# Moving transposes and key sums of a hybrid attention/FFN kernel from TensorE and GpSimd to DMAs

## Chip, core and metric

One NeuronCore of a Trainium2 chip. The metric is device time in microseconds (us) of one execution of the program, as the median of several runs; lower is better. The engines are named as in the profile: PE (TensorE), PEld (its weight loads), DVE (VectorE), ACT (ScalarE), POOL (GpSimd), SP (SyncE, which here only issues DMAs).

## What is computed

Input x is [4, 2048, 256] in float32: 4 sequences of 2048 tokens with 256 features. Four residual layers follow each other:

```
x = x + attn_a(layernorm(x))   # decaying state per head, a scan over the 2048 tokens;
                               # then RMS norm and a 256x256 projection
x = x + ffn(layernorm(x))      # base W (256x256) + a router over 4 low-rank experts (ranks 1, 2, 4, 8);
                               # only the top expert counts, weighted by its softmax
x = x + attn_b(layernorm(x))   # 16 heads of 64; "sequence" is the first axis of length 4, so each of
                               # the 2048 positions attends over 4 keys
x = x + ffn(layernorm(x))      # the same FFN weights
```

attn_b: `qkv = LN(x) @ w_qkv.T`, scores over the 4 keys times 1/16, softmax, weighted sum of the values, `@ w_out.T`, residual.

## The kernel before

Tokens are worked in 16 blocks of P = 128 positions, all S = 4 sequences together, tokens on the 128 partitions. Everything stays in SBUF between load and store. All five engines run a program of their own, and semaphores tie them. Each program is `first_slots()`, then `slot(t)` for the steady part, then `last_slots()`. One slot holds one block's worth of every stage, but of different blocks: while attn_a of block t is scanned, the first FFN and the preparation of attn_b work on block t-1, scores and softmax of attn_b on block t-2, its output and the second FFN on block t-3 or t-4. The order of calls inside `slot` is written out and is the order in which each engine issues; an engine never goes past a call that waits.

Matmuls with large weights are done in float16 with a high and a low part (hi*hi, hi*lo, lo*hi, three matmuls), so each activation that PE takes as its stationary operand must be transposed (features on partitions) and split.

The parts that matter below, with their names (line numbers are in the profile and in the listing):

- **FFN rows.** ACT writes the normalised rows (`rows`, tile XN or XN3). PE transposes them in float32 (`transposes`, L393) into the PSUM tile `tp`. ACT copies `tp` to the float16 tile XTH (`high_T`, L1238), DVE subtracts, XTL <- tp - XTH (`low_T`, L2645). PE then does `rest` (L418, router and expert inputs) and `base` (L436). k = 0 is the first FFN, k = 1 the second.
- **Gates.** POOL makes hg3 (the weighted expert inputs, `router_gate`). PE transposes it (`gate_T`, L425), ACT copies it out (`keep_gT`, L1252), PE does `up` (L444).
- **attn_b.** PE makes queries, keys and values per half h of the heads (`qkv_group`, L384). DVE multiplies queries and keys (`product`, L2713) and sums over 64 (`total`, L2720). The scores are differences against key 0, so three of the four keys are left (NKEY = 3). ACT takes exp, DVE makes PR (`probabilities`). POOL multiplies the three values with their probabilities for one sequence i and half h (`pv`, L2003: PV <- V * PR, 1536 elements per partition) and adds the last key to the middle one (`add_last_key`, L2011, 512 elements). PE sums the two that are left while it transposes them (`o_transposes`, L453, two accumulating transposes for each of 4 tiles). ACT takes the float16 high part (`high_oT`, L1255), DVE the low part (`low_oT`, L2690), PE projects (`out_project`, L461). In the last slots four of the `pv` are done by DVE (L2696).
- **attn_a statistics.** DVE makes mean and variance of x with bn_stats (`head_statistics`, L2593 and L2596), POOL the scale (`row_scale`). The negated mean of the layer norms k = 1 and 3 is a small DVE instruction (`minus_mean`, L2609: SBUF in, SBUF out).

PV is one tile of [128, 4, 3, 512] float32 for both halves of the heads; POOL may overwrite sequence i only when PE has read it (`oT_done`).

```python
def pv(h, i):
    pool.tensor_tensor(PV[:, i, :, :]..., V[h][:, :, :]...,
        PR[h][:, i, :, :, None].broadcast_to([P, NKEY, HH, DH]), ALU.mult).then_inc(pv_done[h], 1)
def add_last_key(h, i):
    pool.tensor_tensor(PV[:, i, 1, :], PV[:, i, 1, :], PV[:, i, 2, :], ALU.add).then_inc(pv_added[h], 1)
```

Of the kernel before, what the change touches and what calls it, by code (L numbers as in the profile page):

```python
# [36 lines left out]
def token_mixer_stack(nc, x, out, ident, same_head, log_decay, qk, norm_w, o_wT, w_qkvT, w_v, w_outT,  # L37
# [3 lines left out]
    assert S == 4 and x.shape[2] == D and NB > 5  # L41

    ctx = ExitStack()
    with ctx:
# [32 lines left out]
        W_UP = sb("W_UP", [3 * UP, D], F16)  # L77
        identity16 = sb("identity16", [P, P], F16)
# [12 lines left out]
        XTH = [sb(f"XTH{k}", [P, ND, S * P], F16) for k in range(2)]  # L91
        XTL = [sb(f"XTL{k}", [P, ND, S * P], F16) for k in range(2)]
        FFN1 = sb("FFN1", [P, 2, S * D])
        XN3 = FFN1[:, 0, :].rearrange("p (s d) -> p s d", s=S)
# [9 lines left out]
        PV = sb("PV", [P, S, NKEY, FH])  # L104
# [5 lines left out]
        OT_HI = sb("OT_HI", [P, NF, S * P], F16)  # L110
        OT_LO = sb("OT_LO", [P, NF, S * P], F16)

        BS = {k: sb(f"BS{k}", [P, S, 6]) for k in (0, 2)}
        MS1 = {k: sb(f"MS1_{k}", [P, S, 2]) for k in (1, 3)}
# [41 lines left out]
        MV = {k: small[:, 480 + S * k:480 + S * (k + 2)].rearrange("p (s a) -> p s a", s=S) for k in (0, 2)}  # L156
# [45 lines left out]
        xT_ready = [sem(f"xT_ready{k}") for k in range(2)]  # L202
# [8 lines left out]
        hgT_done = [sem(f"hgT_done{k}") for k in range(2)]  # L211
        hgT_kept = [sem(f"hgT_kept{k}") for k in range(2)]
# [24 lines left out]
        N_LOADS = (6, 3, 10)  # L237
# [4 lines left out]
        stage_v = FFN1[:, :, :].rearrange("p a n -> p (a n)").rearrange("p (c n) -> p c n", c=NF)  # L242
# [23 lines left out]
        QKV_BANK = (0, 0, 1, 0, 2, 1, 2, 1, 2, 0, 2, 1, 0, 0, 1, 0, 1, 2, 1, 2)  # L266
# [3 lines left out]
        FIRST_SLOT, END_SLOT = 5, NB - 1  # L270
# [3164 lines left out]
```

## Time and profile before

| | |
|---|---|
| median of 3 runs | 1071.38 us (1069.18 to 1071.77) |
| the profiled execution: its own time | 1071.0 us |
| the span in its profile | 1069.2 us |
| PE busy | 1007.3 us (94%) |
| DVE busy | 895.8 us (84%) |
| POOL busy | 865.7 us (81%) |
| ACT busy | 582.7 us (54%) |
| DMA moved | 24.12 MB, mean 23 GB/s |

The span runs from the first to the last instruction; the 1.8 us around it are start and end of the program. Busy is the time with an instruction in work; an engine that issues a DMA is not counted busy for it. The PE figures of single matmuls include the pipeline's depth, so what one costs in a stream is read from the starts of neighbours. In the steady part one slot takes 60.51 us.

### The profile page before, as it was taken

What the parts mean: (1) busy time and instruction counts of PE and PEld (TensorE: products, weight loads), DVE (VectorE), ACT (ScalarE), POOL (GpSimd) and SP (SyncE); (2) the same over time, 40 slices, a digit from 0 to 9 for tenths busy, and PEclk for the clock granted to TensorE, in tenths of its full rate; (3) what the DMA queues carried; (4) which work ended last, traced back from release to release, by engine and by line L of the source; (5) the groups of instructions that cost most, each with busy time, mean ns of one, the idle gap of its engine ahead of it and who ended that gap; (6) DMA issues with size and microseconds to landing.
All of it is one profiled execution on the core that took longest, in us unless ns stands there. A gap on an engine that the chain in (4) does not pass through costs nothing.

```text
span 1069.2 us, 19190 instructions
## 1 busy us (share of the span) xinstructions
PE 1007.3 (94%) x7290; PEld 726.0 (68%) x7290; DVE 895.8 (84%) x1680; ACT 582.7 (54%) x1432; POOL 865.7 (81%) x1006
## 2 busy tenths in 40 slices
PE   4788999999999999999999999999999999999876
PEld 3544576676867777676767777776777767575664
DVE  5769898878989798888989798988989798997962
ACT  4564536455564647565564647565574645545323
POOL 3746978888998989898898989898898976897833
PEclk9699999999999999999999999999999999999988
DMA  7000000000010000000000000000000000000000
GB/s 265 5 20 21 1 2 21 21 21 21 1 40 2 21 21 21 21 21 21 1 24 18 21 21 21 21 20 21 2 21 21 21 21 1 21 1 2 20 20 20
DMA packets 20101, 24.12 MB, mean 23 GB/s; under 512 B 1726, under 2 KB 18731, under 8 KB 19883
## 3 DMA queue, kind: packets, MB, share of 16 engines
q1 hardware_dynamic: 20010, 22.91, 6.4%
q8 instruction: 57, 0.93, 0.4%
q14 instruction: 34, 0.27, 0.1%
HBM read 14.52 MB, written 8.39 MB: 21 GB/s over the span
## 4 chain that ended last, share of the span: by engine, by line
PE 80%; DVE 9%; ACT 4%; POOL 3%; DMA 1%; issue 1%; SPq 1%; POOLq 0%; DVEq 0%
PE qkv_ps L384 34%; PE acc L461 14%; PE tp L453 10%; PE acc L436 7%; PE acc L408 5%; PE tp L393 5%; DVE QK L2713 3%; PE tp L418 2%; DVE SC L2720 2%; DMA X<-in_x 1%; PE tp L400 1%; PE acc L444 1%; PE acc L468 1%; ACT junk_rows L1210 1%; SPq L298 1%
## 5 line engine op out<-in xcount | busy, mean ns | idle before, releaser
L2003 POOL TENSOR_TENSOR PV<-V,PR 128x1536 f32<-128x1536 f32 x124 | 341.7, 2763 | 19.4 <-DVE PR L2737 19.3
L2713 DVE TENSOR_TENSOR QK<-K,qkv_ps 128x1536 f32<-128x1536 f32 x128 | 220.5, 1744 | 30.1 <-PE qkv_ps L384 29.9
L2720 DVE TENSOR_REDUCE SC<-QK 128x24 f32<-128x1536 f32 x128 | 221.3, 1741 | 0.3
L2011 POOL TENSOR_TENSOR PV<-PV 128x512 f32<-128x512 f32 x124 | 157.1, 1274 | 2.3
L384 PE MATMUL qkv_ps<-W_HI,DHI 128*128 128x512 f16 x384 | 145.8, 380 | 2.8 <-ACT V L1224 2.0
L384 PE MATMUL qkv_ps<-W_LO,DHI 128*128 128x512 f16 x384 | 145.8, 380 | 0.0
L384 PE MATMUL qkv_ps<-W_HI,DLO 128*128 128x512 f16 x384 | 145.6, 379 | 0.0
L461 PE MATMUL acc<-W_OUT_HI,OT_HI 128*128 128x256 f16 x512 | 139.6, 273 | 0.1
L461 PE MATMUL acc<-W_OUT_LO,OT_HI 128*128 128x256 f16 x512 | 139.6, 273 | 0.0
L461 PE MATMUL acc<-W_OUT_HI,OT_LO 128*128 128x256 f16 x512 | 139.6, 273 | 0.0
L453 PE MATMUL tp<-identity,PV 128*128 128x128 f32 x1040 | 134.9, 276 | 1.9 <-DVE rest L2652 1.2
L453 PEld LDWEIGHTS tp<-identity,PV 128*128 128x128 f32 x1040 | 120.3, 143 | 17.6 <-issue 2.0
L1255 ACT ACTIVATE OT_HI<-tp 128x512 f16<-128x512 f32 x128 | 75.8, 593 | 61.5 <-PE tp L453 61.2
L384 PE MATMUL qkv_ps<-W_HI,XH 128*128 128x512 f16 x256 | 98.2, 384 | 5.9 <-ACT W_VO L1192 4.6
L2690 DVE TENSOR_TENSOR OT_LO<-tp,OT_HI 128x512 f16<-128x512 f32 x128 | 86.0, 680 | 15.0 <-ACT OT_HI L1255 14.7
L384 PE MATMUL qkv_ps<-W_HI,XL 128*128 128x512 f16 x256 | 98.3, 384 | 0.0
L384 PE MATMUL qkv_ps<-W_LO,XH 128*128 128x512 f16 x256 | 98.0, 383 | 0.0
L1224 ACT ACTIVATE K<-qkv_ps 128x512 f32<-128x512 f32 x96 | 56.7, 594 | 72.9 <-PE qkv_ps L384 72.7
L1210 ACT ACTIVATE junk_rows<-X,NM 128x256 f16<-128x256 f32 x128 | 63.4, 499 | 22.8 <-DVE NM L2609 22.8
L436 PE MATMUL acc<-WF_HI,XTH 128*128 128x256 f16 x256 | 71.2, 278 | 0.0
L1224 ACT ACTIVATE V<-qkv_ps 128x512 f32<-128x512 f32 x96 | 56.6, 591 | 26.6 <-PE qkv_ps L384 25.2
L436 PE MATMUL acc<-WF_LO,XTH 128*128 128x256 f16 x256 | 71.0, 277 | 0.0
(151 smaller groups left out, 2256.8 us busy)
## 6 DMA issues: line engine op xcount, KB each, us to landing
X<-in_x SPq DMA_DIRECT2D x15, 512.0 KB, 3.6
out_x<-X SPq DMA_DIRECT2D x15, 512.0 KB, 3.0
PV<-in_w_qkvT SPq DMA_DIRECT2D x3, 1024.0 KB, 11.7
FFN<-in_w_v SPq DMA_DIRECT2D x1, 1024.0 KB, 5.2
V<-in_w_outT SPq DMA_DIRECT2D x1, 768.0 KB, 6.7
X<-in_x SPq DMA_DIRECT2D x2, 256.0 KB, 3.1
out_x<-X SPq DMA_DIRECT2D x2, 256.0 KB, 2.1
W_FFN<-in_w_ffnT SPq DMA_DIRECT2D x1, 335.0 KB, 3.5
```

The source lines that it names most:

```text
L384: mm = pe.matmul(qkv_ps[QKV_BANK[g]][:, :], a[:, c, i, :], w[:, c, col:col + FH], start=n == 0, stop=n == 3 * ND - 1)
L436: mm = pe.matmul(acc[:, s, :], xT[k][:, c, s * P:(s + 1) * P], w[:, c, 0:D], start=s % 2 == 0 and n == 0, stop=False, skip_group_check=True)
L453: mm = pe.matmul(tp[:, (S * h + i) % 2, q * P:(q + 1) * P], PV[:, i, j, q * P:(q + 1) * P], identity[:, :], is_transpose=True, start=j == ...
L461: mm = pe.matmul(acc[:, s, :], o[:, c, s * P:(s + 1) * P], w[:, c, :], start=n == 0, stop=n == 3 * NF - 1)
L1210: i = act.activation(junk_rows[:, s, :], src[:, s, :], ACT.Square, bias=NM[k][:, s:s + 1], accum_out=MS1[k][:, s, 1:2])
L1224: act.activation(dst, qkv_ps[QKV_BANK[g]][:, :], ACT.Copy, scale=(O_SCALE if kind == "v" else 1.0 / W_SCALE) / W_SCALE).then_inc(qkv_kept[ ...
L1255: act.activation(OT_HI[:, S * h:S * h + S, i * P:(i + 1) * P], tp[:, (S * h + i) % 2, :].rearrange("p (q n) -> p q n", q=NF // 2), ACT.Cop ...
L2003: pool.tensor_tensor(PV[:, i, :, :].rearrange("p j (g d) -> p j g d", g=HH), V[h][:, :, :].rearrange("p j (g d) -> p j g d", g=HH), PR[h][ ...
L2011: pool.tensor_tensor(PV[:, i, 1, :], PV[:, i, 1, :], PV[:, i, 2, :], ALU.add).then_inc(pv_added[h], 1)
L2690: dve.tensor_tensor(OT_LO[:, S * h:S * h + S, i * P:(i + 1) * P], tp[:, (S * h + i) % 2, :].rearrange("p (q n) -> p q n", q=NF // 2), OT_H ...
L2713: dve.tensor_tensor(QK[i % 2][:, :, :], K[h][:, :, :], qkv_ps[QKV_BANK[g]][:, None, :].broadcast_to([P, NKEY, FH]), ALU.mult).then_inc(qkv ...
L2720: summed[i % 2] = mark(dve.tensor_reduce(SC[h][:, i, 1:4, :], QK[i % 2][:, :, :].rearrange("p j (g d) -> p j g d", g=HH), AX.X, ALU.add))
```

## The change

It does seven things.

1. **FFN rows.** `high_T` and `low_T` no longer read PSUM. ACT rounds the rows XN (or XN3) to float16 into the new tile XTS, DVE subtracts from the same rows in SBUF into XTS, and SyncE issues one transposing DMA per block and FFN, `transpose_rows`: XT <- XTS, 16 tiles of 128x128 float16 (512 KB). `ln_T[1]`, `ln_T[3]` and their PE transposes are gone.
2. **Gates.** SyncE transposes hg3 by DMA (`transpose_gates`, 4 tiles, 128 KB). `gate_T` and `keep_gT` are gone; W_UP has 128 rows instead of 96, with zeros.
3. **Keys.** `add_last_key` is gone. GpSimd issues accumulating DMAs (`add_keys`), SBUF to SBUF in float32, for two sequences at a time: key 2 onto key 1, and, when that has landed, key 1 onto key 0. That is 8 DMAs per block of 512 KB each.
4. **Weighted values.** ACT makes the float16 high part of the sum for two sequences (`high_sums`), DVE the low part (`low_sums`: both inputs in SBUF), both into the place of key 2 of PV, and SyncE transposes by DMA (`transpose_sums`, OT <- PV, 16 tiles, 512 KB). `o_transposes`, `high_oT` and `low_oT` are gone. POOL may overwrite PV when that transposing DMA has landed.
5. **Products.** GpSimd keeps all `pv`; DVE's four are gone.
6. **Statistics of attn_a.** ACT sums the rows (`row_sums`) and makes the variance as for k = 1 and 3; DVE has only `minus_mean(0)` of it.
7. **Order.** The calls in all slots are rearranged, the PSUM banks of the groups too; the steady part begins one slot later (FIRST_SLOT 6) and the stores are issued for block t-5. Set-up semaphores are merged, and the staging of w_v uses K's place.

```diff
+            def transpose_rows(k, a=0, z=S):
+                sp.dma_start_transpose(XT[k][:, a:z, :, :, :].rearrange("p s l c n -> p (s l c) n"),
+                                       XTS[:, a:z, :, :].rearrange("p s l d -> p (s l d)")
+                                       ).then_inc(xT_done[k][a // 2], 16)
+            def transpose_gates(k, a=0, z=S):
+                sp.dma_start_transpose(hgT[:, a:z, :], hg3[k][:, a:z, :, :].rearrange("p s a r -> p (s a r)")
+                                       ).then_inc(hgT_done[k][a // 2], 16)
+            def transpose_sums(h, p):
+                sp.dma_start_transpose(OT[:, h, 2 * p:2 * p + 2, :, :, :].rearrange("p i l q n -> p (i l q) n"),
+                                       PVS[:, 2 * p:2 * p + 2, :, :].rearrange("p i l n -> p (i l n)")
+                                       ).then_inc(oT_done[h][p], 16)
...
-        PV = sb("PV", [P, S, NKEY, FH])
+        PV = sb("PV", [P, NKEY, S, FH])
+        PVS = PV[:, NKEY - 1, :, :].bitcast(F16).rearrange("p i (l n) -> p i l n", l=2)
...
-            def add_last_key(h, i):
-                pool.tensor_tensor(PV[:, i, 1, :], PV[:, i, 1, :], PV[:, i, 2, :], ALU.add
-                                   ).then_inc(pv_added[h], 1)
+            def add_keys(h, i, j, done):
+                pool.dma_start(PV[:, j - 1, i:i + 2, :], PV[:, j, i:i + 2, :], accum_op=ALU.add
+                               ).then_inc(done[h][i // 2], 16)
...
-            def high_oT(h, i):
...
+            def row_sums(b, a=0, z=S):
+                for s in range(a, z):
+                    i = act.activation(junk_sums[:, s, :], X[b % 2][:, s, :], ACT.Identity,
+                                       accum_out=MS1[0][:, s, 0:1])
+                i.then_inc(ln_sum, 1)
...
+            def high_T(k, rows, a=0, z=S):
+                act.activation(XTS[:, a:z, 0, :], rows[:, a:z, :], ACT.Copy).then_inc(xT_high[k], 1)
+            def high_sums(h, p):
+                act.activation(PVS[:, 2 * p:2 * p + 2, 0, :], PV[:, 0, 2 * p:2 * p + 2, :], ACT.Copy
+                               ).then_inc(sum_high[h], 1)
...
+            def low_T(k, rows, a=0, z=S):
+                dve.tensor_tensor(XTS[:, a:z, 1, :], rows[:, a:z, :], XTS[:, a:z, 0, :], ALU.subtract
+                                  ).then_inc(xT_low[k], 1)
+            def low_sums(h, p):
+                dve.tensor_tensor(PVS[:, 2 * p:2 * p + 2, 1, :], PV[:, 0, 2 * p:2 * p + 2, :],
+                                  PVS[:, 2 * p:2 * p + 2, 0, :], ALU.subtract).then_inc(sum_low[h], 1)
```

How the order moves. First GpSimd, in the middle of a steady slot, where the products of the first half of the heads are made; before:

```order
L2003 TENSOR_TENSOR PV<-V,PR 128x1536
L2011 TENSOR_TENSOR PV<-PV 128x512 [waits pv_done0]
L2003 TENSOR_TENSOR PV<-V,PR 128x1536
L2037 TENSOR_TENSOR XD<-XLT 128x768 [waits xlT_ready]
L2016 TENSOR_TENSOR YSQ<-YSQ 128x512
L2011 TENSOR_TENSOR PV<-PV 128x512 [waits pv_done0]
```

The same place in the changed kernel, up to the first products of the second half (XL is `low_x`, RMS `rms_scale`):

```order
L2033 TENSOR_TENSOR PV<-V,PR 128x3x512
L2041 DMA PV<-PV 128x1024 [waits pv_done0]
L2067 TENSOR_TENSOR XD<-XLT 128x768 [waits xlT_ready]
L2046 TENSOR_TENSOR YSQ<-YSQ 128x512
L2077 TENSOR_TENSOR DLO<-XD,DHI 128x768 [waits dh_ready]
L2041 DMA PV<-PV 128x1024 [waits keys_2_added0_2]
L1990 TENSOR_SCALAR VE<-MS_3 128x4 [waits ln_var3]
L1991 TENSOR_TENSOR RS<-VE,m_half 128x4 [waits pool_step]
L1992 TENSOR_TENSOR NR<-NM,RS 128x4 [waits pool_step]
L2072 TENSOR_TENSOR XL<-XLT,XH 128x1024
L2050 TENSOR_TENSOR RMS<-MS,m_half 128x4 [waits ms_ready]
L2033 TENSOR_TENSOR PV<-V,PR 128x3x512 [waits oT_done0_0,p_ready1]
```

The adds of L2011 are replaced by DMA issues of L2041, half of which wait for an earlier DMA, and the next products wait for a transposing DMA (`oT_done0_0`).

DVE, around the low parts of the weighted values and of the rows of the second FFN; before:

```order
L2690 TENSOR_TENSOR OT_LO<-tp,OT_HI 128x4x128 [waits oT_high0]
L2720 TENSOR_REDUCE SC<-QK 128x24 [waits qkv_kept13]
L2629 TENSOR_SCALAR MS<-tp 128x4 [waits squares_totalled]
L2720 TENSOR_REDUCE SC<-QK 128x24 [waits qkv_kept16]
L2645 TENSOR_TENSOR XTL<-tp,XTH 128x1024 [waits xT_high1]
L2727 TENSOR_REDUCE small<-SC 128x32 [waits dve_step]
```

In the changed kernel, with the rows of the first FFN behind them:

```order
L2797 TENSOR_TENSOR PV<-PV 128x2x512 [waits sum_high0]
L2755 TENSOR_TENSOR XTS<-XN,XTS 128x4x256 [waits xT_high1]
L2811 TENSOR_TENSOR QK<-K,qkv_ps 128x1536 [waits dve_step,qkv_done5,qkv_kept0]
L2811 TENSOR_TENSOR QK<-K,qkv_ps 128x1536 [waits dve_step,qkv_done6]
L2818 TENSOR_REDUCE SC<-QK 128x24 [waits qkv_kept5]
L2818 TENSOR_REDUCE SC<-QK 128x24 [waits qkv_kept6]
L2759 SCALAR_TENSOR_TENSOR rest<-tp,BROW 128x332 [waits rest_done1]
L2755 TENSOR_TENSOR XTS<-XN,XTS 128x4x256 [waits xT_high0]
```

L2797 is `low_sums` and L2755 `low_T`: both read two tiles in SBUF, where the low parts before (L2690, L2645) read one tile in PSUM and one in SBUF. A steady slot has four of the first and two of the second.

SyncE had two DMAs in a steady slot, a load and a store. Now it has ten, in this order: rows of the first FFN, gates of the second, sums (1, 0), gates of the first, store, sums (1, 1), (0, 0) and (0, 1), load, rows of the second FFN. All but the load stand behind a wait for an engine.

## Rows read from the trace of the kernel before

**Rows 1.** The page: busy time of each engine; what DMAs moved in 40 slices; the chain.

```profile
PE 1007.3 (94%) x7290; PEld 726.0 (68%) x7290; DVE 895.8 (84%) x1680; ACT 582.7 (54%) x1432; POOL 865.7 (81%) x1006
GB/s 265 5 20 21 1 2 21 21 21 21 1 40 2 21 21 21 21 21 21 1 24 18 21 21 21 21 20 21 2 21 21 21 21 1 21 1 2 20 20 20
PE 80%; DVE 9%; ACT 4%; POOL 3%; DMA 1%; issue 1%; SPq 1%; POOLq 0%; DVEq 0%
```

**Rows 2.** Windows (stretch, busy of PE, PEld, DVE, ACT, POOL): one steady slot, the end.

```profile
475.73:536.24 60.51, 60.51 (x454) 44.15 (x453) 53.56 (x102) 35.65 (x89) 53.77 (x61) 1.00 0.06 18
955.00:1016.00 61.00, 56.76 (x417) 40.19 (x417) 51.58 (x67) 27.29 (x67) 49.18 (x43) 1.00 0.03 10
```

**Rows 3.** The chain through that slot (start, length, what): one piece of each removed PE kind.

```profile
478.15 0.87 PE tp L393 x8
...
483.84 0.87 PE tp L453 x8
...
493.39 0.22 PE tp L425 x4
```

**Rows 4.** Groups of instructions (busy us, mean ns): what is removed and the nearest sizes.

```profile
L2011 POOL TENSOR_TENSOR PV<-PV 128x512 f32<-128x512 f32 x124 | 157.1, 1274 | 2.3
L2690 DVE TENSOR_TENSOR OT_LO<-tp,OT_HI 128x512 f16<-128x512 f32 x128 | 86.0, 680 | 15.0 <-ACT OT_HI L1255 14.7
L1255 ACT ACTIVATE OT_HI<-tp 128x512 f16<-128x512 f32 x128 | 75.8, 593 | 61.5 <-PE tp L453 61.2
L1289 ACT ACTIVATE XH<-XLT 128x1024 f16<-128x1024 f32 (+1 forms) x17 | 16.9, 994 | 0.1
L2042 POOL TENSOR_TENSOR XL<-XLT,XH 128x1024 f16<-128x1024 f32 (+1 forms) x17 | 34.8, 2046 | 2.0 <-ACT XH L1289 2.0
L1210 ACT ACTIVATE junk_rows<-X,NM 128x256 f16<-128x256 f32 x128 | 63.4, 499 | 22.8 <-DVE NM L2609 22.8
```

**Rows 5.** Timeline of DVE in the slot: low part of the rows; statistics of attn_a.

```profile
480.18 1.22 DVE L2645 TENSOR_TENSOR XTL<-tp,XTH 128x1024 f16<-128x1024 f32 x1 [1.48 <-ACT XTH L1238]
...
486.52 1.40 DVE L2593 BATCH_NORM_STATS2 BS<-X 128x6 f32<-128x256 f32 x4
487.95 0.39 DVE L2596 BATCH_NORM_AGGREGATE small<-BS 128x2 f32<-128x6 f32 x4
```

**Rows 6.** Who waited for whom in that slot: GpSimd, the first and last of six (total, times, longest).

```profile
POOL nc L1967 <- ACT junk L1244: 1.7, 1, 1.7
...
POOL RMS L2020 <- DVE MS L2629: 0.2, 1, 0.2
```

**Rows 7.** Timeline near the end: DVE products (two SBUF inputs) beside GpSimd's small instructions.

```profile
1024.52 3.44 DVE L2696 TENSOR_TENSOR PV<-V,PR 128x1536 f32<-128x1536 f32 x2
1024.53 1.81 POOL L1979 TENSOR_TENSOR sel<-eq,cu 128x16 f32<-128x16 f32 x1
1026.42 1.61 POOL L1985 TENSOR_TENSOR ge<-e,sel 128x16 f32<-128x16 f32 x1
1028.11 0.21 POOL L1986 TENSOR_TENSOR g<-ge,si 128x16 f32<-128x16 f32 x1
```

**Rows 8.** Timeline: a small DVE instruction during a GpSimd product; then all instances of its line.

```profile
177.61 2.75 POOL L2003 TENSOR_TENSOR PV<-V,PR 128x1536 f32<-128x1536 f32 x1
178.71 1.69 DVE L2609 TENSOR_SCALAR NM<-MS 128x4 f32<-128x4 f32 x1
...
L2609 DVE TENSOR_SCALAR NM<-MS x34: 169/468/2482, 18.6 to 1051.4; 128x4 f32<-128x4 f32 x30, 128x2 f32<-128x2 f32 x4
```

**Rows 9.** Timeline of SyncE: the loads of two blocks (start, time in issue).

```profile
475.73 0.37 SPq L286 DMA_DIRECT2D X<-in_x  x1
...
536.23 0.37 SPq L286 DMA_DIRECT2D X<-in_x  x1
```

**Rows 10.** DMA issues (KB each, median us from issue to landing).

```profile
X<-in_x SPq DMA_DIRECT2D x15, 512.0 KB, 3.6
PV<-in_w_qkvT SPq DMA_DIRECT2D x3, 1024.0 KB, 11.7
```

More of the change, by code:

```diff
@@ L40, in token_mixer_stack @@
     NB = T // P
[L41 removed]
+    assert S == 4 and x.shape[2] == D and NB > 6
     ctx = ExitStack()
@@ L90, in token_mixer_stack @@
         Y = sb("Y", [P, ND, S, P])
[L91 to L94, printed above, removed]
+        XTS = sb("XTS", [P, S, 2, D], F16)
+        XT = [sb(f"XT{k}", [P, S, 2, ND, P], F16) for k in range(2)]
+        XN3 = sb("XN3", [P, S, D])
         XLT = sb("XLT", [P, ND, S, P])
@@ new lines, in first_slots @@
+                high_sums(0, 0)
+                act.wait_ge(xd_ready, 6)
+                high_d(DHI[0])
+                act.wait_ge(ln_mean[3], 3)
+                variance(X3, 3)
+                residual(X[0], R[0])
+                act.wait_ge(qkv_done[18], 4)
+                keep_qkv(18)
+                act.wait_ge(qkv_done[19], 4)
+                keep_qkv(19)
+                act.wait_ge(s_ready[1], 4)
+                softmax_exp(1)
+                act.wait_ge(ln_scale[3], 3)
+                rows(X3, XN3, 3)
@@ L2921, in first_slots @@
+                probabilities(1)
+                dve.wait_ge(xT_high[1], 1)
+                low_T(1, XN3)
+                dve.wait_ge(sum_high[0], 4)
+                low_sums(0, 1)
+                dve.wait_ge(qkv_done[6], 3)
+                product(0, 3)
                 dve.wait_ge(rest_done[1], 1)
                 keep_rest(1)
-                dve.wait_ge(qkv_kept[0], 3)
+                dve.wait_ge(qkv_done[5], 3)
+                product(0, 2)
+                dve.wait_ge(xT_high[0], 5)
@@ L2962, in first_slots @@
+                minus_mean(0)
                 below_maximum(0)
-                dve.wait_ge(oT_high[1], 7)
-                low_oT(1, 2)
+                dve.wait_ge(qkv_kept[11], 3)
+                product(1, 1)
+                dve.wait_ge(vo_done, 3)
+                add_value_0(R[0])
+                dve.wait_ge(qkv_done[15], 3)
                 product(1, 2)
@@ new lines, in first_slots @@
+                router_sum(1)
+                total(3, 0, 3)
+                dve.wait_ge(qkv_done[4], 4)
+                product(0, 1)
+                dve.wait_ge(rest_done[0], 6)
+                keep_rest(0)
+                total(3, 0, 1)
+                below_maximum(0)
+                dve.wait_ge(ln_sum, 7)
+                minus_mean(0)
+                dve.wait_ge(lg_ready[0], 6)
+                maximum(0)
+                dve.wait_ge(sum_high[1], 5)
+                low_sums(1, 0)
```

3451 lines of the change are left out of this document (1755 added, 1696 removed).

## The prediction

> **What bounds the kernel now.** I read the page first: PE is busy 94% of the span, and it carries 80% of the chain that ended last [rows 1]. The windows then show the steady part: a block is loaded every 60.50 us [rows 9], and in that slot PE is busy all 60.51 us, DVE 53.56, POOL 53.77, ACT 35.65 [rows 2]. So PE is the bound; but POOL and DVE are only 7 us behind, and what PE gives back is worth at most those 7 us unless they are relieved too.
>
> **What the change takes from PE.** Per slot 8 groups of `o_transposes` and 2 groups of row transposes go, each 8 transposes, 0.87 us on the chain, and 2 `gate_T` of 0.22 us [rows 3]: 10 x 0.87 + 2 x 0.22 = 9.1 us. PE falls to 60.5 - 9.1 = 51.4 us per slot. Nothing is added on PE (`up` has more rows of weights, not more columns). PE is no longer the bound, whatever else happens.
>
> **ACT.** Off: 8 `high_oT` at 0.593 (4.7) and two copies of gates (about 1.1, as such a copy of 512 elements). On: 4 `high_sums` of 1024 elements at 0.994 (4.0) and, for the attn_a statistics, 8 instructions of 256 elements at 0.499 with about 0.19 for reading the sum (5.5) [rows 4]. 35.65 - 5.8 + 9.5 = 39.3 us. It stays covered by 20 us of idle time.
>
> **DVE.** Off: 8 `low_oT` at 0.68 (5.4) [rows 4] and the bn statistics of attn_a, 1.40 + 0.39 + about 0.3 (2.1) [rows 5]. On: 4 `low_sums` of 1024 elements, as the low part of the rows, 1.22 each (4.9) [rows 5], and one `minus_mean`, 0.17 [rows 8]. `low_T` stays at 1.22. 53.6 - 7.5 + 5.1 = 51.2 us, before what follows.
>
> **Blocking between DVE and POOL: the term that the code does not show.** `low_sums` and `low_T` read both inputs from SBUF; before, one input was in PSUM. Near the end of the old kernel DVE does products with both inputs in SBUF, and beside them POOL's `sel` takes 1.81 us and `ge` 1.61, where their neighbour of the same kind takes 0.21: POOL stands for 1.6 and 1.4 us of DVE's 1.72 [rows 7]. The other direction: a DVE instruction of 4 elements that starts 1.10 us into a POOL product ends when that ends (178.71 + 1.69 = 180.40 against 177.61 + 2.75 = 180.36), while at its shortest it takes 0.17 [rows 8]. Each waits for the other's instruction to end. A slot has 6 such instructions, and POOL is nearly always in work. To POOL each costs nearly its 1.22 us; I take 1.1, the share of rows 7: 6.6 us per slot. To DVE each costs the rest of the running POOL instruction; the median of L2609 is 0.30 above its shortest, its worst 2.3 [rows 8]; with POOL fuller I take 0.6: 3.6 us, DVE 54.8. The low end for both is 0, if each falls into the other's idle time.
>
> The Trainium skill, "SBUF — State Buffer", section "Who interferes with whom", says that a DVE instruction with two SBUF inputs contends with a GpSimd instruction that reads SBUF and that the later one waits for the whole of the other. By that rule POOL loses 6 x 1.22 = 7.3 instead of 6.6 us, and the forecast would be 11 us higher; that it reaches `low_sums` of this size no row before shows.
>
> **POOL.** It is busy 53.77 of 60.51 us; six waits take 4.5 us, the longest 1.7 [rows 6], and 2.3 us are gaps between dependent small instructions, so its own work takes 56.0 us. Off: 8 `add_last_key`, 1.26 each from start to start (10.1) [rows 4]. On: one small instruction for the variance (0.3). That leaves 46.2 us, plus 8 issues of accumulating DMAs. No row shows a DMA issued by POOL. Bounds: 0.37 us, what SyncE takes for one [rows 9]; 2.05 us, what POOL takes to walk 1024 elements per partition, as many as one such DMA moves [rows 4]. POOL makes even small things slowly, so I take 1.1 us, nearest to the add of 1.27 that it replaces [rows 4]. 8 x 1.1 = 8.8 us, so 55.0, and with the blocking 61.6 us. The adds were removed for DMAs that cost almost as much to issue.
>
> For the issue only a page has a price: the Trainium skill, "DMA: Bandwidth & Descriptors", section "Specifications", puts the first byte of a DMA issued by GpSimd at about 1 us, against 0.6 through SyncE; an estimate from it is 1.0 per issue, and a forecast 13 us lower.
>
> **The loop through PV.** POOL may overwrite a pair of sequences only after products, two accumulating DMAs, `high_sums`, `low_sums` and a transposing DMA. A 512 KB load lands 3.6 us after issue [rows 10]; an accumulating DMA reads twice that, so 3.6 to 7.2, and a transposing one I bound likewise. With 3.6: 5.5 (two products) + 2 x 3.6 + 1.0 + 1.2 + 0.6 + 0.4 + 3.6 = 19.5 us, twice per slot, 39 of 61. Each engine takes its turn, so waits are added, but POOL has 12 to 14 us of other work between the last issue and the next products of that pair. Behind a product that waits stand POOL's row scales and gates, and behind those ACT's rows and PE's `up`; PE has 9 us to spare for that. I take 1 us of waits per slot: POOL 62.6 us. The DMAs move some 8 MB per slot; in the first slice of the old kernel they moved 265 GB/s [rows 1], at which that is 31 us, so they are covered by half. SyncE issues ten DMAs, each behind a wait; at 0.37 that is 4 us, and a late one holds the next, part of the range.
>
> **Sum.** The slot goes from 60.5 to 62.6. POOL's work exists for 16 blocks: 16 x 2.1 = +34 us. At the end, where one block's chain is bare, two accumulates replace one add (2 x 3.6 - 1.3 = +5.9) and three transposes by DMA replace PE's (3 x (3.6 - 0.9) = +8.1), while PE, busy 56.8 of 61 us in the window before the last [rows 2], gives back its 9.1: +5. Against the profiled execution's own 1071.0 us (the runs' median is 1071.4, the same) this is **1110 us**. The likeliest case's own range is 1080 to 1150.
>
> **Rivals.**
>
> *Faster: POOL's issues are cheap and PE's gift counts.* Place: the 8 issues of L2041. With an issue of c, POOL's slot is 46.2 + 8c + 6.6 + 1.0; it beats 60.5 below c = 0.84. At SyncE's 0.4, and with half of the blocking in idle time, POOL is 46.2 + 3.2 + 3.3 + 1.0 = 53.7 and DVE with 54.8 plus some 2 us of gaps and waits is the bound: 57 us, 16 x -3.5 + 5 = -51, so 1020 us (1000 to 1060). For it: SyncE's issue is short, and all four engines would lie within 52 to 57 us, as if balanced. Against it: every POOL row, and that blocking costs POOL something even then.
>
> *Much slower: the loop through PV binds.* At 7.2 us for each of its DMAs: 5.5 + 14.4 + 1.0 + 1.2 + 0.6 + 0.4 + 7.2 = 30.3, twice 60.6, and with ACT, DVE and SyncE each busy with something else when their turn comes (1.5 us x 3 x 2 = 9) 69.6 us per slot: 16 x 9.1 + 10 = +156, 1227 us; between the ends about 1170. For it: three 1 MB loads issued together took 11.7 us to land [rows 10], so crowded DMAs are late. Against it: DMA engines are idle more than half of the time.
>
> *The same:* terms cancel within 0.3% (3.2 us, about what a measurement of this kernel can tell from no change). It needs a slot of 60.0 to 60.4.
>
> That the change does not do what it says can be left out: the transposes are gone from PE's order.
>
> **Chances.** Forecast 0.43, faster rival 0.31, loop 0.19, same 0.07. Slower by over 0.3%: 0.43 + 0.19 = 0.62. The 8-in-10 range takes in the forecast case, nearly all of the faster one and half of the loop: 1010 to 1185 us.
>
> **What would show each step.** PE's slot work near 51.4 us with new idle time. Groups of `low_sums` and `low_T` on DVE with a mean well above 1.22 (1.8 by my count), and small POOL instructions stretched to over 1 us while they run; means of 1.2 and no stretched ones would refute the blocking. Issues of L2041 on POOL's queue near 1.1 us. The wait of POOL's products (L2033) for a transposing DMA: about 1 us per slot by the forecast, over 8 in the loop's case. A slot of 62.6 us with POOL in work for nearly all of it. I am wrong if POOL idles for several us per slot, or if the slot is below 60.

## The result, and the profile after

| | median | ratio to before, 95% interval |
|---|---|---|
| before | 1070.9 us (1069.2 to 1071.8) | |
| changed | 1230.9 us (1227.2 to 1233.5) | 1.1494 (1.1458 to 1.153) |

The changed kernel is 15% slower. The prediction was slower, but 1110 us, with a range that ended at 1185; the measured time lies outside it. Its rival "much slower" had named 1227 us. The times below are medians of the fast executions; a1, a6 and a14 had one slow one each, which is left out (with it a1 is 1223 and a6 1199, the figures that later expectations use).

The page of the changed kernel: busy time of the engines, the granted clock and the DMA share in 40 slices, the two DMA queues that matter, the chain.

```profile
PE 930.7 (76%) x5866; PEld 594.1 (48%) x5866; DVE 938.7 (76%) x1466; ACT 608.1 (50%) x1556; POOL 888.6 (72%) x1031
PEclk9788989998999798898989988998979999889756
DMA  6113656666576667576666856666666766666571
q1 hardware_dynamic: 237370, 77.45, 30.6%
q0 software_dynamic: 18432, 67.12, 30.3%
DMA 25%; POOL 21%; DVE 21%; PE 20%; ACT 6%; issue 4%; SPq 2%; POOLq 0%; DVEq 0%; ACTq 0%
DMA XT<-XTS 13%; POOL PV L2033 10%; DMA OT<-PV 7%; PE acc L610 7%; PE qkv_ps L549 7%; DVE XTS L2755 5%; DVE PV L2797 4%; DVE SC L2818 3%; PE tp L583 3%; DVE QK L2811 3%; DMA PV<-PV 2%; DMA hgT<-hg 2%; POOL PV L2041 2%; ACT XN L1241 1%; POOL
```

Against [rows 1] no engine is a bound any more: PE fell from 94% to 76%, DVE from 84 to 76, POOL from 81 to 72 (the 72% has its issues of DMAs in it, 119.5 us in all). The chain was PE for 80%; now DMA, POOL, DVE and PE share it, with 20 to 25% each. That is what a latency-bound kernel looks like: each engine waits for another in turn.

Windows over two steady slots, from load to load (stretch, length, busy of PE, PEld, DVE, ACT, POOL, then granted clock, DMA share, GB/s). They answer to [rows 2]; POOL's figure includes its issues here.

```profile
470.85:540.71 69.86, 57.22 (x365) 36.67 (x364) 58.47 (x89) 36.96 (x97) 55.19 (x62) 0.90 0.65 125
540.71:611.43 70.72, 55.84 (x365) 36.09 (x364) 59.32 (x90) 37.06 (x97) 53.20 (x62) 0.93 0.64 123
```

A slot takes 70.3 us instead of 60.5. POOL is in work for 54.2 of it and DVE for 58.9. The prediction had POOL in work nearly all of a slot of 62.6.

The slots are not the whole of it. SyncE issues the load of block 5 at 231.97 us before and at 276.70 in the changed kernel, that of block 15 at 838.77 and at 965.04. So of the 158.5 us by which the span grew (1069.2 to 1227.7), 45 lie ahead of the load of block 5, 82 in the ten slots between the two loads, and 32 behind.

Who waited for whom, over the whole run (total us, times, longest):

```profile
PE tp L583 <- DMA XT<-XTS: 119.1, 27, 25.3
DVE rest L2759 <- PE tp L583: 89.6, 25, 8.7
ACT junk L1264 <- DVE rest L2759: 84.5, 22, 12.1
POOL PV L2033 <- DMA OT<-PV: 75.5, 36, 8.2
...
POOL nc L1997 <- ACT junk L1264: 64.3, 17, 6.9
```

Read from below: POOL's `router_logits` (`nc`) waits for ACT's norms, these for DVE's `keep_rest`, that for PE's `rest`, and that for the transposing DMA of the FFN rows. This is a second loop with a DMA in it beside the one through PV; at its end POOL waits 64.3 us in all, at the end of the one through PV 75.5. The prediction had costed the one through PV and not this one.

DMA issues (KB each, median us from issue to landing), and all instances of the two transposes on SyncE's queue (min, median, max ns in issue; us to landing):

```profile
PV<-PV POOLq DMA_DIRECT2D x128, 512.0 KB, 5.2
X<-in_x SPq DMA_DIRECT2D x15, 512.0 KB, 5.2
...
OT<-PV SPq DMA_TRANSPOSE x64, 4.9
...
XT<-XTS SPq DMA_TRANSPOSE x34, 6.1
hgT<-hg SPq DMA_TRANSPOSE x34, 2.7
...
L298 SPq DMA_TRANSPOSE XT<-XTS x34: 1232/3642/6327, 29.5 to 1211.2; - x34
...
DMA to landing us min/median/max: 3.1/6.1/10.3
...
L307 SPq DMA_TRANSPOSE OT<-PV x64: 1686/2126/5302, 124.6 to 1190.7; - x64
```

Two sizes to note: a transposing DMA lands 4.9 to 6.1 us after its issue (3.6 was taken [rows 10]), and it holds SyncE's queue for 2.1 to 3.6 us, not for the 0.37 of a load [rows 9].

The chain through one stretch (start, length, what):

```profile
511.15 4.27 DMA OT<-PV
...
531.19 6.29 DMA OT<-PV
...
537.61 7.47 POOL PV L2033 x2
...
546.76 2.08 ACT XN L1241 x4
...
548.93 1.07 ACT XTS L1260
...
550.02 4.29 DVE XTS L2755
...
554.32 9.47 DMA XT<-XTS
...
563.84 1.86 PE tp L583 x24
```

The two loops meet in this chain: two transposes of sums, POOL's products, its row scale, then a transpose of rows. From POOL's row scale to PE's `rest` it takes 17 us, 9.5 of them one DMA that runs beside the accumulating ones, 4.3 a `low_T` that takes 1.2 undisturbed (a1, below). DVE and POOL in that moment (timeline; start, length):

```profile
546.75 0.93 POOL L2041 DMA_DIRECT2D PV<-PV  x1
547.45 5.76 POOL L2033 TENSOR_TENSOR PV<-V,PR 128x1536 f32<-128x1536 f32 x2
...
550.02 4.28 DVE L2755 TENSOR_TENSOR XTS<-XN,XTS 128x1024 f16<-128x1024 f32 x1 [0.50 <-ACT XTS L1260]
```

`low_T` starts while the first of two products runs and ends 1.1 us after the second, about its own undisturbed time: DVE waited through the rest of the first and the whole of the second.

### The profile page after: what moved, and what is told of

The parts are those of the page before. It is cut to its first block, busy times and chain, and to the rows that moved or that the text cites. A ratio compares the mean times of both kernels' runs of the same rounds, so it can differ in the third digit from the quotient of the medians.

```text
span 1227.7 us, 16339 instructions
## 1 busy us (share of the span) xinstructions
PE 930.7 (76%) x5866; PEld 594.1 (48%) x5866; DVE 938.7 (76%) x1466; ACT 608.1 (50%) x1556; POOL 888.6 (72%) x1031
## 3 DMA queue, kind: packets, MB, share of 16 engines
q0 software_dynamic: 18432, 67.12, 30.3%
## 4 chain that ended last, share of the span: by engine, by line
DMA 25%; POOL 21%; DVE 21%; PE 20%; ACT 6%; issue 4%; SPq 2%; POOLq 0%; DVEq 0%; ACTq 0%
DMA XT<-XTS 13%; POOL PV L2033 10%; DMA OT<-PV 7%; PE acc L610 7%; PE qkv_ps L549 7%; DVE XTS L2755 5%; DVE PV L2797 4%; DVE SC L2818 3%; PE tp L583 3%; DVE QK L2811 3%; DMA PV<-PV 2%; DMA hgT<-hg 2%; POOL PV L2041 2%; ACT XN L1241 1%; POOL RS L2054 1%
## 5 line engine op out<-in xcount | busy, mean ns | idle before, releaser
L2033 POOL TENSOR_TENSOR PV<-V,PR 128x1536 f32<-128x1536 f32 x128 | 391.6, 3095 | 80.4 <-DMA OT<-PV 75.5
L610 PE MATMUL acc<-W_OUT_HI,OT 128*128 128x256 f16 x1024 | 183.9, 283 | 16.3 <-DVE X L2780 15.8
L610 PE MATMUL acc<-W_OUT_LO,OT 128*128 128x256 f16 x512 | 144.9, 283 | 0.0
L2041 POOL DMA_DIRECT2D PV<-PV x128 | 119.5, 938 | 31.0 <-DMA PV<-PV 11.9
L583 PE MATMUL tp<-WF_HI,XT 128*128 128x83 f16 x512 | 46.4, 234 | 119.2 <-DMA XT<-XTS 119.1
L1241 ACT ACTIVATE XN<-X,NR,RS 128x256 f32<-128x256 f32 x192 | 99.5, 588 | 68.4 <-POOL NR L1992 68.3
L2797 DVE TENSOR_TENSOR PV<-PV 128x1024 f16<-128x1024 f32 x64 | 104.1, 1626 | 28.3 <-ACT PV L1272 28.3
L610 PEld LDWEIGHTS acc<-W_OUT_HI,OT 128*128 128x128 f16 x1024 | 104.0, 102 | 38.2 <-issue 18.8
L1282 ACT ACTIVATE XN<-X,NR,RS 128x256 f32<-128x256 f32 x64 | 33.3, 590 | 176.1 <-POOL NR L2057 176.1
L594 PE MATMUL acc<-WF_HI,XT 128*128 128x256 f16 x512 | 102.9, 298 | 2.6 <-DVE R L2801 2.4
L2755 DVE TENSOR_TENSOR XTS<-XN,XTS 128x1024 f16<-128x1024 f32 (+1 forms) x34 | 86.7, 2551 | 19.2 <-ACT XTS L1260 19.1
L1272 ACT ACTIVATE PV<-PV 128x1024 f16<-128x1024 f32 x64 | 66.9, 1046 | 65.2 <-DMA PV<-PV 65.1
```

Of the source, the lines that this page charges most:

```text
L583: mm = pe.matmul(rest_ps(a, z)[:, s - a, :], XT[k][:, s, l, c, :], w[:, c, D:D + REST], start=n == 0, stop=n == 3 * ND - 1)
L594: mm = pe.matmul(acc[:, s, :], XT[k][:, s, l, c, :], w[:, c, 0:D], start=s % 2 == 0 and n == 0, stop=False, skip_group_check=True)
L610: mm = pe.matmul(acc[:, s, :], OT[:, c // 4, s, l, c % 4, :], w[:, c, :], start=n == 0, stop=n == 3 * NF - 1)
L1241: i = act.activation(dst[:, s, :], src[:, s, :], ACT.Identity, scale=RS[k][:, s:s + 1], bias=NR_[k][:, s:s + 1])
L1272: act.activation(PVS[:, 2 * p:2 * p + 2, 0, :], PV[:, 0, 2 * p:2 * p + 2, :], ACT.Copy).then_inc(sum_high[h], 1)
L2033: pool.tensor_tensor(PV[:, :, i, :].rearrange("p j (g d) -> p j g d", g=HH), V[h][:, :, :].rearrange("p j (g d) -> p j g d", g=HH), PR[h][ ...
```

## Experiments

Kernels a... start from the changed kernel, b... from the one before. "us" is the median; the ratio is to the kernel before, timed on the same chip. All a kernels but a4 and a11 leave out a part of the computation and measure time alone; a4, a11, b1 and b2 compute everything. Where a transposing DMA is gone (a5, a6, a7, a8, a12, a14), its tile is set to zero once and PE multiplies zeros; whether that touches the granted clock (0.97 in a slot of a7, 1.00 in a12, 0.94 in a2, which keeps the transposes) is not shown. The gates' transposing DMAs stay in every a kernel.

| kernel | taken away | us | ratio (95%) |
|---|---|---|---|
| changed | | 1231 | 1.149 (1.146 to 1.153) |
| a1 | blocking | 1218 | 1.138 (1.131 to 1.146) |
| a6 | row transposes | 1198 | 1.115 (1.108 to 1.121) |
| a5 | sum transposes | 1184 | 1.106 (1.101 to 1.112) |
| a8 | both transposes | 1107 | 1.035 (1.032 to 1.038) |
| a14 | both transposes, blocking | 1049 | 0.980 (0.979 to 0.982) |
| a9 | bytes of the key sums | 1157 | 1.081 (1.080 to 1.083) |
| a15 | bytes of the key sums and their landings | 1136 | 1.063 (1.057 to 1.070) |
| a2 | key sums | 1103 | 1.030 (1.029 to 1.032) |
| a13 | key sums, blocking | 1085 | 1.014 (1.012 to 1.016) |
| a7 | key sums, both transposes | 1067 | 0.996 (0.994 to 0.998) |
| a12 | the same, blocking | 1012 | 0.945 (0.943 to 0.946) |

**a1: one SBUF input instead of two.**

```diff
-dve.tensor_tensor(XTS[:, a:z, 1, :], rows[:, a:z, :], XTS[:, a:z, 0, :], ALU.subtract
+dve.tensor_tensor(XTS[:, a:z, 1, :], rows[:, a:z, :],
+                  nought[:, :, None].broadcast_to([P, z - a, D]), ALU.subtract
```

`nought` is the element `small[:, 496:497]` of PSUM, set to zero once. The same in `low_sums`.

> Leaves out: the subtraction of the rounded high part in low_T and low_sums; they subtract one PSUM element (zero) instead, so that only one input is read from SBUF. Everything else as changed. Both theories expect low_T (mean 2.55 us before this edit) and low_sums (1.63) to fall to about 1.2 and POOL's products (3.10) to fall back to 2.76. Theory 1, the DMA chains bind (rows -> XTS -> transposing DMA -> rest -> logits -> gates -> products, and products -> key sums -> transposing DMA -> products): only the part of low_T on the chain comes back, 1.3 us for each of two row chains and 0.4 for two sums, about 3 us of a 70.5 us slot: 1180 us (1160 to 1210). Theory 2, the blocking between DVE and POOL binds: POOL gets back 2.7 us and DVE 4.3 us per slot and the waits that follow them, a slot of 63 us: 1110 us.

Measured: 1218 us. By the ratios that is some 12 us less, with intervals that touch (1.131 to 1.146 against 1.146 to 1.153): a small gain at most. The two lines of DVE before the edit, then after it (busy, mean ns):

```profile
L2797 DVE TENSOR_TENSOR PV<-PV 128x1024 f16<-128x1024 f32 x64 | 104.1, 1626 | 28.3 <-ACT PV L1272 28.3
L2755 DVE TENSOR_TENSOR XTS<-XN,XTS 128x1024 f16<-128x1024 f32 x30 | 84.0, 2799 | 10.8 <-ACT XTS L1260 10.7
```

```profile
L2800 DVE TENSOR_TENSOR PV<-PV,small 128x1024 f16<-128x1024 f32 x64 | 77.6, 1212 | 40.4 <-ACT PV L1273 40.4
L2757 DVE TENSOR_TENSOR XTS<-XN,small 128x1024 f16<-128x1024 f32 x30 | 36.4, 1213 | 14.2 <-ACT XTS L1261 14.2
```

So the blocking is there, 74 us of DVE's time on these two lines over the run, and it goes with the second SBUF input; POOL's products fell with it, from 3.10 to 2.84 us. Neither theory's time came (1180 and 1110). In the traced execution, which took 1234 us, `low_sums` and `low_T` wait longer for ACT (28.3 and 10.7 us became 40.4 and 14.2), and PE's wait for the rows' DMA grew from 119.1 to 159.8 us. Most of the blocking is hidden here.

**a2: no key sums; a5: no sum transposes; a6: no row transposes.** In a2 the `add_keys` are gone and `high_sums` waits for `pv_done`. In a5 and a6 the transposing DMA is gone and its waits go to `sum_low` or `xT_low`:

```diff
-act.wait_ge(keys_1_added[0][0], 16 * b + 16)      # a2
+act.wait_ge(pv_done[0], NSTEP * b + 2)
-pool.wait_ge(oT_done[1][0], 16 * b)               # a5
+pool.wait_ge(sum_low[1], 2 * b - 1)
-pe.wait_ge(xT_done[0][0], 16 * b + 16)            # a6
+pe.wait_ge(xT_low[0], b + 2)
```

> Leaves out: the 8 accumulating DMAs of a slot; high_sums waits for the products themselves. Takes away 7.5 us of issues on POOL, two landings of 5.2 us in each pair's chain and 4 MB of reads and writes from the DMA engines. Theory 1 (the DMA chains bind, in part through contention): the row transposes (median 6.1, beside the accumulates 9.5 us) land in about 4, the PV chain is 10 us shorter each time, and the slot falls to POOL's remaining 48 us of work plus waits or DVE's 57, about 60 us: 1070 us. Theory 2 (blocking or engine work binds): only the issues come back, 7.5 us of POOL: slot 63, 1110 us. If the chain of the rows binds alone and contention has no part, 66 us or more: 1160.

> Leaves out: the 4 transposing DMAs of the sums in a slot; out_project and the next products wait for low_sums instead. Takes 4 holds of SyncE (2.1 us each) and 4.9 us of landing away from the loop through PV. If the loop through PV is the tightest chain: POOL's 4.8 us of waits per slot for it go, and with SyncE's holds the row transposes start up to 4 us earlier: slot 64 to 65, 1130 us. If the chain of the rows is the tightest: POOL waits for the router instead and the time falls by 2 us per slot or less: 1200 us or more.

> Leaves out: the 2 transposing DMAs of FFN rows in a slot; rest and base wait for low_T instead. Takes 6.1 and 9.5 us of landing and 3.6 us holds of SyncE from the chain of the rows. If the chain of the rows is the tightest: the 6 us that POOL waits for the router's logits go and the two chains shrink by 15 us together: slot 62, 1100 us or below. If the loop through PV is the tightest: the 6 us turn into more waits for the sums' transposes, slot 67 or more, 1180 us.

Measured: 1103, 1184 and 1198 us, so 128, 47 and 33 us. a2's time lies between its first two theories (1070 and 1110) and nearer the second, in which engines bind. But its trace has the row transposes landing in 4.3 us, as the first said, and its slot is 61.3 us with no engine busy for more than 55.4; a13 and a15 below take the second apart. a5 meets neither case of its expectation. a6 came out near its second case (1180 us; POOL's waits for the sums' transposes grow), which would make the loop through PV the tightest, and that a5 denies: no single loop is. The wait of POOL that grew, in a5 (`nc`, 64.3 us in the changed kernel) and in a6 (`PV`, 75.5):

```profile
POOL nc L1966 <- ACT junk L1232: 77.2, 19, 7.4
```

```profile
POOL PV L2015 <- DMA OT<-PV: 110.8, 37, 10.2
```

Take one loop's DMA away and the other loop's wait grows. In a6 PE's wait for the gates' DMA grows too, from 39.8 to 85.5 us. That led to taking out both.

**a8: no transposes of rows or sums; a7: no key sums either.** The edits of a5 and a6 together, and those of a2.

> Leaves out: all transposing DMAs of rows and sums; the accumulating ones stay. If transposes and accumulates slow each other by contention for the DMA engines, the accumulates land in 4 us or less instead of 5.2, and the gain is the 79 us of both alone or more: 1150 us or less. If each costs only by its place in a chain: accumulates stay at 5.2 us, gain below 79 us: 1150 to 1180.

> Leaves out: the accumulating DMAs, the transposing DMAs of the sums and those of the FFN rows, all together (taken out one at a time they gave 1103, 1184 and 1199 us against 1231, so 128, 47 and 32 us). If the three cost on one shared path and overlap little, the gains add: 207 us, 1024 us. If POOL and DVE then bind (DVE 57 us of work per slot, POOL 46 and its gaps): slot 59, near 1050. If what is left is a clock effect or the new order itself, it stays at 1090 or above.

Measured: 1107 and 1067 us. Together the transposes cost 124 us, more than the 47 + 33 of each alone: where one is gone, a path through the other takes over. a7 lies between the cases of its expectation (1024 or 1050, and 1090 or more). Transposes and key sums together cost 164, less than 124 + 128: these stand partly in one loop, and the time of either hides some of the other. The accumulates land in 4.6 us without the transposes (5.2 with), and the row transposes in 4.3 without the accumulates (6.1 with): beside each other they are 0.6 to 1.8 us later, the smaller part of each landing.

a7 is the measure of the whole idea. With these DMAs free of charge the kernel is as fast as before (0.996), its slot 58.1 us, PE busy 53.6 and DVE 55.4. That slot is 2.4 us shorter than the old one, and still the time is the same: the load of block 5 stands at 263.44 us instead of 231.97. The start costs 31 us, the ten slots after it give back 36. In a12 the start is still 23 us longer. So a part of the loss lies in the first slots and comes from what these runs keep (the new order, the gates' DMAs, the steady part that begins one slot later); which of them is open.

**a9: accumulates of 16 elements a row; a15: as small, but aside of the data, and `high_sums` does not wait for them.** (In a15 and in a4, to make room, two set-up weights are staged in OT.)

```diff
-pool.dma_start(PV[:, j - 1, i:i + 2, :], PV[:, j, i:i + 2, :], accum_op=ALU.add      # before
+pool.dma_start(PV[:, j - 1, i:i + 2, 0:16], PV[:, j, i:i + 2, 0:16], accum_op=ALU.add   # a9
+pool.dma_start(aside[:, j - 1, h, i:i + 2, :], aside[:, 2, h, i:i + 2, :], accum_op=ALU.add  # a15
```

> Leaves out: the key sums but for 16 of 512 elements of each row; number, order and waits of the accumulating DMAs stay. Issue on POOL should stay at 0.94 us, landing fall to about 2 us. If the bytes are what costs (length of landing and contention with the transposes), most of the 128 us comes back: about 1130 us, the 7.5 us of issues per slot being hidden in POOL's idle time in part. If POOL's issues cost it: 1190 us or more, as 7.5 of the 8 us per slot stay.

> Leaves out: the key sums. POOL still issues its 8 accumulating DMAs per slot at their places, of 16 elements a row as in a9 (1157 us), but between tiles aside, and high_sums waits for the products alone, as in a2 (1103 us). If POOL's time for the issues costs the 54 us between a2 and a9: about 1150 us. If the two landings of 3.0 us in each pair's chain cost them: about 1105 us, since POOL has 10 us per slot to spare.

Measured: 1157 and 1136 us. The issues on POOL in the two (busy, mean ns):

```profile
L2041 POOL DMA_DIRECT2D PV<-PV x128 | 166.6, 1308 | 20.2 <-POOL PV L2033 11.7 <-issue 5.8 <-DMA PV<-PV 1.8
```

```profile
L2048 POOL DMA_DIRECT2D aside<-aside x128 | 122.3, 960 | 28.0 <-issue 13.7 <-POOL PV L2036 11.6 <-DMA aside<-aside 1.5
```

From 1231 down, in this order of taking away, the 128 us are: bytes 74; the landings that `high_sums` waits for, with a9's dearer issues, 21; the issues, 0.96 us of POOL each, 33, although POOL is idle for 13.0 us of a slot of a2. a15 falls between its two cases, and so does a9 (1130 and 1190). I had expected a9's issue to stay at 0.94; it takes 1.31, with 34816 packets on the queue for 18432 in the changed kernel and in a15, where a partition's piece is one run of bytes.

**a11: one part undone, POOL adds the keys.** `pool.dma_start(..., accum_op=ALU.add)` becomes `pool.tensor_tensor(..., ALU.add)` on the same tiles.

> Undoes one part: POOL adds the keys itself, 8 adds of 1024 elements at 2.05 us or, with the second SBUF port shared, 2.5 (16 to 20 us per slot), in place of 8 issues of 0.94 and landings of 5.2 us; all transposes stay DMAs. POOL's work is then 54 - 7.5 + 16.4 + 2 = 65 us. If the length of the chain and the contention cost more than POOL's work: faster than the change, POOL-bound at about 66 us per slot, 1160 us. If POOL's work counts as much as the chain: slower than the change, above 1240 us.

```profile
L2041 POOL TENSOR_TENSOR PV<-PV 128x1024 f32<-128x1024 f32 x128 | 318.3, 2488 | 6.6 <-POOL PV L2033 0.4 <-issue 0.4
...
492.92:565.77 72.85, 55.84 (x366) 35.45 (x364) 63.00 (x89) 37.17 (x96) 67.96 (x62) 0.95 0.31 62
```

Measured: 1248 us (ratio 1.166, 1.164 to 1.168), slower than the change, as its second case said. POOL is busy 68.0 of 72.9 us in this slot, 67.7 of 70.4 in the next: this version is bound by POOL. So the accumulating DMAs do pay against whole adds on POOL; that the way of the kernel before (PE adds two of the keys as it transposes, POOL one) pays more still is likely from its 1071 us, but no run puts it into the changed kernel.

**a13, a14, a12: a1's edit on top of a2, a8 and a7.**

> As a7_no_dma_chain (no accumulating, no row and no sum transposes by DMA), and the second input of low_T and low_sums is one PSUM element, so the subtraction of the high part is left out too. In a7 the slot is 58.2 us with DVE busy 55.4 and PE 53.7, and low_T takes 2.15, low_sums 1.58 us instead of 1.2. If the blocking between DVE and POOL binds once the DMA chains are gone: DVE loses 2 x 0.95 + 4 x 0.37 = 3.4 us of 55.4, slot 55, about 1015 us. If the path that alternates between PE, DVE and POOL (a7's chain: PE 44%, DVE 30%, POOL 11%) binds and not DVE's work: 1050 to 1067 us.

> Leaves out: the accumulating DMAs and the subtraction of the high part in low_T and low_sums (second input one PSUM element). The same edit gave 8 us with the key sums there (1231 to 1223) and 55 us with no DMA chains at all (1067 to 1012). If the key sums' chain is what hides the blocking: 1103 - 40 = about 1060 or below. If the transposing DMAs hide it just as well: 1103 - 8 = 1095.

> Leaves out: the transposing DMAs of rows and sums and the subtraction of the high part (second input one PSUM element); the accumulating DMAs stay. If the transposes' chain is what hides the blocking: 1107 - 40 = about 1065. If the key sums' chain hides it: 1107 - 8 = about 1099.

Measured: 1085, 1049 and 1012 us. The same edit is worth some 12 us in the changed kernel, 18 without the key sums, 58 without the transposes and 55 without both. So the transposing DMAs hide the blocking: behind each `low_T` and `low_sums` stands a transpose, and DVE has waiting time to lose. a2 and a13 show it most plainly: the slot is 61.3 us in both, though DVE is busy 55.4 us of it in a2 and 52.3 in a13; the 18 us lie in the start and the end. Without the chains the blocking costs all it takes: the slot goes from 58.1 us in a7 to 54.3 in a12. The steady slot of a12 (as above):

```profile
520.09:574.37 54.28, 52.49 (x365) 34.30 (x364) 51.95 (x89) 36.95 (x97) 43.92 (x54) 1.00 0.09 25
```

These are the engines' own works: PE 52.5 at the full clock (51.4 by the prediction), DVE 52.0 (51.2), ACT 37.0 (39.3), POOL 43.9 (46.2 less 2.3 of gaps, 43.9).

**a4: two staging tiles for the rows.** `XTS` doubled, and ACT's wait for `xT_done[1]` ahead of `high_T(0)` dropped.

> Complete computation. The staging tile of the FFN rows, shared by both FFNs in the change, is doubled, and high_T(0) no longer waits for the transposing DMA of the other FFN (14 us of such waits over the profiled run). If the shared tile lengthens the chain of the rows: up to 1 us per slot and the DMA of k=0 starts earlier: 1205 to 1215 us. If SyncE's order and its holds (3.6 us per row transpose) decide when that DMA starts: 1225 to 1235, no change.

Measured: 1227 us (1.146, 1.143 to 1.149), no change clear of noise beside 1.149 (1.146 to 1.153). The shared tile is not what binds.

**b1, b2: the smallest part alone, on the kernel before.** The gates are transposed by DMA; b2 places `up(0)` a group later on PE.

```diff
-pe.wait_ge(hgT_kept[0], b + 2)
+pe.wait_ge(hgT_done[0][0], 16 * b + 16)    # the DMA; an ACT instruction of one element keeps the order
 up(0)
```

> Complete computation. The kernel before with one part of the change alone: the gates are transposed by DMAs from SyncE into a tile of their own for each FFN; keys, rows and sums stay as before. PE loses two groups of gate_T per slot (0.39 us each) and 1.3 us per slot of waits for POOL's hg; ACT's copy (0.59) becomes an instruction of one element. If a small transposing DMA (landing 2.3 us) fits between POOL's hg and PE's up (2.1 us apart for k = 0, 4.6 us for k = 1): 0.8 us per slot back, 1058 us (1045 to 1066). If its latency lands in PE's order and PE, the bound here, waits 1 to 2 us per slot for it: 1075 to 1095 us, and even the smallest of the change's DMAs costs more than it gives.

> Complete computation. b1_gates_by_dma (1080 us) with PE's order changed in the steady slots: up(0) stands one group of projections (2.3 us) later, and the group 10 stands ahead of out_project(0), so that the latency of the gates' DMA (2.4 us after an issue that holds SyncE's queue 1.2 us) falls beside PE's work. If PE's wait for that DMA (27 us over the run, 1.4 us a time) is all that made b1 slower: the slot falls from 60.97 to about 59.5, 1055 to 1062 us, faster than the kernel before. If out_project(0) then waits for DVE's later add instead: 1068 to 1080.

Measured: b1 1080 us (1.008, 1.006 to 1.010), b2 1080 us (1.009, 1.008 to 1.011), each against its own runs of before: 1% slower, clear of noise. PE waited 27.2 us in b1 and 23.0 in b2:

```profile
PE acc L462 <- DMA hgT<-hg: 27.2, 19, 7.2
```

```profile
PE acc L462 <- DMA hgT<-hg: 23.0, 13, 7.2
```

b1 shows that even where PE is the bound and two groups of transposes leave it, a DMA of 2.4 us between two engines costs more than it gives. 20 of its 27.2 us of waits lie in the first and last slots; between the loads of blocks 6 and 15 they are 7.0 us. b2 changes the steady slots alone, and there the wait fell from 7.0 to 2.1 us, yet the slot stayed at 61.0 us in both, against 60.5 before. So this wait is not what makes the steady slot longer; what does stays open. The time is that of b2's second case (1068 to 1080).

No version that computes everything beat the kernel before.

## Why the prediction was wrong, step by step

**PE is no longer the bound: right.** 51.4 us were predicted; a12 has 52.5. In the changed kernel PE's work takes 56.5, at a granted clock of 0.92 instead of 1.00 [rows 2]. The prediction had no term for the clock. PE carries 20% of the chain, so these 4 us per slot are a part of the loss that no run takes away alone.

**ACT and DVE's own work: right** within 2.3 and 0.8 us (a12).

**POOL's work: right where it was counted.** Own work 43.9 (46.2 less 2.3 of gaps were predicted), issues 0.94 us each (1.1 taken, at bounds of 0.37 and 2.05).

**Blocking: right in kind, sizes off, and the price wrong.** POOL lost 2.8 us per slot (54.2 - 7.5 - 43.9), not 6.6: its products went from 2.76 to 3.10 us, where whole 1.2 us per DVE instruction had been taken. DVE lost 6.9 us (58.9 - 52.0), not 3.6: 4.8 on the six instructions (`low_sums` mean 1.63, `low_T` 2.80, 1.21 undisturbed; a mean of 1.8 was predicted) and 2.1 on others. The Trainium skill, "SBUF — State Buffer", section "Who interferes with whom", has the later of two such instructions wait for the whole of the other. By `low_T` at 550.02 the trace agrees in part: it waits for the product that runs, but then the next product, which comes later than `low_T`, goes first. The sum charged the 6.6 us in full to the slot. a1 shows that in this kernel the whole of it is worth some 12 us of 1231, under one microsecond per slot.

**The failed step: "I take 1 us of waits per slot".** POOL's work with issues, blocking and gaps is 54.2 + 2.3 = 56.5 us of a slot of 70.3; 13.8 us are waits. With the measured slot the prediction's own sum comes out: 16 x 9.8 + 5 = 162 us, against 160. So the slot is the term that missed. (That the sum fits is no proof of its form: for a7 it gives 16 x -2.4 + 5 = -33 us, and -4 were measured.) Three things were wrong in the 1 us:

1. *The loop through PV was compared with POOL's other work alone.* "POOL has 12 to 14 us of other work between" holds nearly (some 14 us between the two lines below), but the way from the last accumulate of a pair to the landing of its transpose takes 17.2 us, where the prediction's terms give 3.6 + 1.0 + 1.2 + 0.6 + 0.4 + 3.6 = 10.4. The landings are longer, and ACT and DVE have other things to do when their turn comes. POOL's other work waits too, for ACT, DVE and PE, which wait for other DMAs; a chain is not covered by work that itself stands in such a chain.

```profile
520.34 0.94 POOL L2041 DMA_DIRECT2D PV<-PV  x1
...
537.61 7.47 POOL L2033 TENSOR_TENSOR PV<-V,PR 128x1536 f32<-128x1536 f32 x2 [1.92 <-DMA OT<-PV]
```

2. *A loop was missing.* Rows, `high_T`, `low_T`, transposing DMA, `rest`, norms, logits, gates had been PE's transposes of 0.87 us. Its DMAs were only priced in the tail ("3 x (3.6 - 0.9)"). Taken out alone they give 33 us, with the sums' 124.
3. *DMA sizes.* 3.6 us was the low end (3.6 to 7.2) for landings; 5.2, 4.9 and 6.1 were measured. SyncE's 4 us of issues per slot are 2 x 3.6 + 4 x 2.1 + 2 x 1.2 = 18 us for the transposes alone. And the DMA engines were not "covered by half": their share of a slot was 0.65 and 0.64.

**The rival "much slower".** 69.6 us per slot and 1227 us against 70.3 and 1231. Its kind was right (DMA latency in loops, every engine waiting its turn), its "over 8 us" of POOL's wait for the sums' transpose was not: that wait is 75.5 us in 36 times, some 5 per slot, and POOL waits nearly as long for the router (64.3). It reached its number with landings of 7.2 us that were about 5, in one loop where there are two; that these two errors offset each other and gave 1227 is luck. "DMA engines are idle more than half of the time" did not hold (0.65 busy), a9's bytes were worth 74 us, and idle engines say nothing about latency. So its chance of 0.19 was put low on a wrong reason.

**Faster rival.** It asked for an issue below 0.84 us, and the issue was 0.94. a15 and a2 show the issues worth 33 us. a7, without these DMAs at all, has a slot of 58.1 us, near this rival's 57, but takes 1067 us and not 1020, because of the longer start.

## What to carry to other kernels

Work that moves from an engine to a DMA leaves a sum of busy times and enters a chain. Before costing it by engine, write down each loop in which one buffer or one row travels through all engines, put the landing (5 us, not the bandwidth) at each DMA, and compare the loop with the slot; work that waits in one loop does not hide another. Look at the first and last slots too: here nearly half of the loss lies there. And a cost that a trace shows clearly, here 74 us of DVE blocked, may be worth little (some 12 us) while a longer wait stands behind it: take it out alone before mending it.

## What the runs showed of the hardware

- A transposing DMA of fp16 within SBUF holds SyncE's queue: 1.2 us for the gates, a median of 1.9 for the sums and rows (512 KB) in a2 with little else in flight, 2.1 and 3.6 in the changed kernel. The load of a block, which stands behind two of them on SyncE, lands in 5.2 us; 3.9 without them (a5) and 3.6 before.
- With 512 KB it lands after 4.3 to 4.4 us where no large accumulating DMA runs (a2, a9, a11), and after 4.9 to 6.1, at most 10.3, beside them. The fixed part is large: an accumulate of 512 KB lands in 4.6 us (a8), one of 16 KB in 2.3 (a15) to 3.0 (a9). The Trainium skill, "DMA: Bandwidth & Descriptors", section "Latency and other measured facts", speaks of a fixed cost of about 2 us; a15's 2.3 is near it, a9's 3.0 is not.
- POOL's issue of an accumulating DMA takes 0.94 us, for 512 KB and 16 KB alike if the piece of each partition is contiguous (0.96), and 1.31 if it is in two pieces.
- A DVE instruction with two SBUF inputs can wait for one product of POOL and then for the next as well (`low_T`, 4.3 us for 1.2).
